# Attention block with two norms and a ternary layer: values stored with columns of ones, one product per head, another layout of the scratch, and a reordered tail

### What is the reference?

```python
qkv = einsum('bsi,oi->bso', x, W_qkv)            # x: [4, 4096, 1024], 16 heads of 64
Q, K, V = split into heads; Q, K = rope(Q), rope(K)
scores = einsum('bhqd,bhkd->bhqk', Q, K) / sqrt(64), causal
attn = softmax(scores); o = einsum('bhqk,bhkd->bhqd', attn, V)
x = layernorm(x + einsum('bsi,oi->bso', o, W_o))
x_int = clip(round(x / scale), -127, 127)         # ternary layer with quantized activations
x = layernorm(x + einsum('bsi,oi->bso', x_int * scale, W_ternary) + bias)
```

### Which lines change?

The value scratch holds, per pair of heads and key tile, 192 columns: 64 of head 0, 64 of ones, 64 of head 1. One product with 128 of these columns gives values and sums of one head, in a bank of its own. Both banks are copied to SBUF, and the logarithm reads the copy. The scratch of keys and queries has the half index inside the row, so that one transfer loads each. There are 4 buffers for rotated keys and 6 for y. The tail runs four projections in a row, over 8 banks, with a part of the norms and of the quantizing on ScalarE. The first load of the rotation tables is issued one weight load earlier. Norms in the loop are done two steps later.

```diff
@@ order of the pieces behind the loop, banks
-PIECES += _ff(11) + _o(12) + _o(13) + _t(12) + _ff(12) + _t(13)
-for _g in range(14, NT):
-    PIECES += _o(_g) + _ff(_g - 1) + _t(_g)
-PIECES += _ff(NT - 1)
+PIECES += _ff(11) + _o(12) + _o(13) + _o(14) + _o(15) + _t(12) + _ff(12) + _t(13) + _ff(13)
+PIECES += _t(14) + _ff(14) + _t(15) + _ff(15)
+TAIL = NOVER + 2
+BANK = [p % 2 if p < TAIL else (2 + p - TAIL) % 8 for p in range(len(PIECES))]
+banks = [pFl[0], pFl[1], half(pSC[0], 0), half(pSC[0], 1), half(pSC[1], 0), half(pSC[1], 1), pAS[0], pAS[1]]
@@ scratch
-    k_scr = ap(nc.dram_tensor("k_scr", [4, 2, 128, S], BF16, kind="Internal"))
-    v_scr = ap(nc.dram_tensor("v_scr", [NPAIR, 128, NKT, 128], BF16, kind="Internal"))
-    q_scr = ap(nc.dram_tensor("q_scr", [4, 2, 128, 2048], BF16, kind="Internal"))
+    k_scr = ap(nc.dram_tensor("k_scr", [4, 128, 2, S], BF16, kind="Internal"))
+    v_scr = ap(nc.dram_tensor("v_scr", [NPAIR, 128, NKT, 192], BF16, kind="Internal"))
+    q_scr = ap(nc.dram_tensor("q_scr", [4, 128, 2, 2048], BF16, kind="Internal"))
-            krot = [sbp(f"krot{i}", [128, 1024], BF16) for i in range(2)]
+            krot = [sbp(f"krot{i}", [128, 1024], BF16) for i in range(NROT)]
@@ pool_prog
-            wkload(2)
             csload(0)
+            wkload(2)
             wkload(3)
             csload(1)
@@ kv_load
-                for b in range(4):
-                    h, e = b // 2, b % 2
-                    r = slice(((j % 2) * 2 + h) * 32, ((j % 2) * 2 + h + 1) * 32)
-                    sy.dma_start(out=k_run[bi][b * 32:(b + 1) * 32, 0:n * 128],
-                                 in_=k_scr[j // 2, e, r, 0:n * 128]).then_inc(s_kr[bi], 16)
-                    ...
+                rows = slice((j % 2) * 64, (j % 2) * 64 + 64)
+                sy.dma_start(out=k_run[bi][:, 0:n * 128],
+                             in_=k_scr[j // 2, rows, :, 0:n * 128].rearrange("p e c -> (p e) c")
+                             ).then_inc(s_kr[bi], 16)
+                ...
@@ av
                 if n == 0:
                     te.wait_ge(s_vr[bi], 16 * (it // 2 + 1))
                     if it >= 1:
-                        te.wait_ge(s_cp, it)
-                        te.wait_ge(s_ln, it)
+                        te.wait_ge(s_cp, 2 * it)
...
                     for hh in range(2):
-                        te.matmul(pAV[hh * 64:(hh + 1) * 64, c0:512],
-                                  v_run[bi][:, t * 128 + hh * 64:t * 128 + (hh + 1) * 64],
-                                  exp_b[u % 4][:, hh * 512 + off:hh * 512 + off + nc_],
-                                  tile_position=(0, hh * 64), **place)
-                    for hh in range(2):
-                        mm = te.matmul(pSM[hh * 64:(hh + 1) * 64, c0:512], ones_v[:],
-                                       exp_b[u % 4][:, hh * 512 + off:hh * 512 + off + nc_],
-                                       tile_position=(0, hh * 64), **place)
+                        w0 = t * 192 + hh * 64
+                        mm = te.matmul(pAS[hh][:, c0:512], v_run[bi][:, w0:w0 + 128],
+                                       exp_b[u % 4][:, hh * 512 + off:hh * 512 + off + nc_], **place)
@@ act_prog
             def tail(it):
-                sc.wait_ge(s_av, UNIT0[it + 1])
                 if it >= 1:
-                    sc.wait_ge(s_an, it)
-                sc.activation(recb[:], pSM[:], ACTF.Ln).then_inc(s_ln, 1)
-                sc.wait_ge(s_ln, it + 1)
+                    sc.wait_ge(s_an, 2 * it)
+                for hh in range(2):
+                    sc.wait_ge(s_cp, 2 * it + hh + 1)
+                    sc.activation(recb[hh * 64:(hh + 1) * 64, :], avs[(1 - hh) * 64:(2 - hh) * 64, hh * 512:(hh + 1) * 512],
+                                  ACTF.Ln).then_inc(s_ln, 1)
+                sc.wait_ge(s_ln, 2 * it + 2)
                 sc.activation(recb[:], recb[:], ACTF.Exp, scale=-1.0).then_inc(s_rec, 1)
...
+            for g in range(12, NT):
+                rstd_after(PIDX[("O", g, 1, 0)])
+                tail_norm(g, 0)
+                if g >= 14:
+                    take(PIDX[("T", g - 2, 0, 0)])
+                if g >= 13:
+                    tail_quant(g - 1)
+            tail_quant(NT - 1)
+            for g in range(12, NT):
+                if g + 2 < NT:
+                    take(PIDX[("T", g + 2, 0, 0)])
+                rstd_after(PIDX[("F", g, 1, 0)])
+                if g < NT - 1:
+                    tail_norm(g, 1)
@@ dve_prog
             def copy_av(it):
                 v.wait_ge(s_av, UNIT0[it + 1])
                 if it >= 1:
-                    v.wait_ge(s_an, it)
-                v.tensor_copy(avc[:], pAV[:]).then_inc(s_cp, 1)
+                    v.wait_ge(s_an, 2 * it)
+                    v.wait_ge(s_ln, 2 * it)
+                for hh in range(2):
+                    v.tensor_copy(half(avs, hh), pAS[hh][:]).then_inc(s_cp, 1)
@@ scale_av
-                v.tensor_tensor(attn_n[:, cols], avc[:], recb[:], ALU.mult).then_inc(s_an, 1)
+                for hh in range(2):
+                    r = slice(hh * 64, (hh + 1) * 64)
+                    v.tensor_tensor(attn_n[r, cols], avs[r, hh * 512:(hh + 1) * 512], recb[r, :], ALU.mult).then_inc(s_an, 1)
@@ norms in the loop
-                    else:
-                        norm_after(p - 1)
+                for p in (DONE[s - 3] if s >= 3 else []):
+                    norm_after(p)
```

More of the change, by code:

```diff
@@ L65 @@
     ITEM0.append(ITEM0[-1] + NITEM[_p[0]])
+TAIL = NOVER + 2
+BANK = [p % 2 if p < TAIL else (2 + p - TAIL) % 8 for p in range(len(PIECES))]
+BEFORE = [max((r for r in range(p) if BANK[r] == BANK[p]), default=None) for p in range(len(PIECES))]
 UPFRONT = 80
@@ L85 @@
 LAST_ROT = [max(n for n, r in enumerate(ROT) if r[1] == i) for i in range(NCH)]
+TAILN = [(g, 0) for g in range(12, NT)] + [(g, 1) for g in range(12, NT - 1)]
 ROT_P = [PIDX[(kind, i, q, 1 if kind == "K" else 0)] for kind, i, q in ROT]
@@ L131, in build_nc @@
         k_run = [sb(f"k_run{i}", [128, S], BF16) for i in range(2)]
-        v_run = [sb(f"v_run{i}", [128, NKT * 128], BF16) for i in range(2)]
+        v_run = [sb(f"v_run{i}", [128, NKT * 192], BF16) for i in range(2)]
         q_run = [sb(f"q_run{i}", [128, 512], BF16) for i in range(2)]
@@ L135, in build_nc @@
         recb = sb("recb", [128, 512], F32)
-        avc = sb("avc", [128, 512], F32)
+        avs = sb("avs", [128, 1024], F32)
+        bias_row = avs[0:1, :]
         pSC = [ps(f"pSC{i}", [128, 1024], F32) for i in range(2)]
-        pAV = ps("pAV", [128, 512], F32)
-        pSM = ps("pSM", [128, 512], F32)
+        pAS = [ps(f"pAS{i}", [128, 512], F32) for i in range(2)]
         pFl = [ps(f"pFl{i}", [128, 512], F32) for i in range(2)]
@@ L153, in build_nc @@
             rsin = sbp("rsin", [128, 1024], BF16)
-            krot = [sbp(f"krot{i}", [128, 1024], BF16) for i in range(2)]
-            v_stg = [sbp(f"v_stg{i}", [128, 4 * 1024], BF16) for i in range(2)]
+            krot = [sbp(f"krot{i}", [128, 1024], BF16) for i in range(NROT)]
+            v_stg = [sbp(f"v_stg{i}", [128, 4 * 1536], BF16) for i in range(2)]
         w_oT = sb("w_oT", [128, 8 * 1024], BF16)
         w_fT = sb("w_fT", [128, 8 * 1024], BF16)
-        y = [sb(f"y{i}", [128, 1024], F32) for i in range(4)]
+        y = [sb(f"y{i}", [128, 1024], F32) for i in range(NY)]
         uf = [sb(f"uf{i}", [128, 1024], F32) for i in range(2)]
@@ L185, in build_nc, with bank_of @@
         half = lambda b, h: b[:, h * 512:(h + 1) * 512]
+        banks = [pFl[0], pFl[1], half(pSC[0], 0), half(pSC[0], 1), half(pSC[1], 0), half(pSC[1], 1), pAS[0], pAS[1]]
+        def bank_of(p):
+            return banks[BANK[p]][:, :]
         def wait_taken(e, p):
@@ L272, in kv_load @@
                     last = 2 * sl + 1
+                    for b in range(NROT):
+                        sy.wait_ge(s_kst[b], 16 * (8 // NROT) * (last + 1))
                     for b in range(2):
-                        sy.wait_ge(s_kst[b], 16 * 4 * (last + 1))
                         sy.wait_ge(s_vst[b], 16 * (sl + 1))
@@ L296, in xo_load @@
                         sy.wait_ge(s_vst[b], 16 * 4)
-                        sy.wait_ge(s_kst[b], 16 * 32)
-                sy.dma_start(out=y[g % 4][:], in_=x_own[g * 128:(g + 1) * 128, :]).then_inc(s_xo[g % 4], 16)
+                    for b in range(NROT):
+                        sy.wait_ge(s_kst[b], 16 * 64 // NROT)
+                sy.dma_start(out=y[g % NY][:], in_=x_own[g * 128:(g + 1) * 128, :]).then_inc(s_xo[g % NY], 16)
             def out_store(g):
                 sy.wait_ge(s_yo, g + 1)
-                sy.dma_start(out=out[g * 128:(g + 1) * 128, :], in_=y[g % 4][:]).then_inc(s_out[g % 4], 16)
+                sy.dma_start(out=out[g * 128:(g + 1) * 128, :], in_=y[g % NY][:]).then_inc(s_out[g % NY], 16)
             def out_moves(p):
@@ L308, in out_moves @@
                 kind, g, h, _ = PIECES[p]
-                if kind == "F" and h == 0 and 4 <= g + 2 < NT:
```

(89 more changed lines are left out.)

75 lines of the change are left out of this document (36 added, 39 removed).

### What does the profiler show before the change?

The page is one execution under the profiler, slowest core; times in us unless marked ns, Lnnn a source line. Parts: engine busy times, 40 slices in busy tenths (PEclk is TensorE's granted clock), DMA queues, the critical chain, the costliest instruction groups (busy, mean ns, idle before and its releaser), DMA issues.

```text
span 972.9 us, 18983 instructions; the slowest of 8 cores (962.6 to 972.9 us)
## 1 busy us (share of the span) xinstructions
PE 882.0 (91%) x6052; PEld 366.2 (38%) x6052; DVE 411.5 (42%) x863; ACT 614.9 (63%) x789; POOL 20.8 (2%) x42
## 2 busy tenths in 40 slices
PE   3949999987999999999999997999999999998674
PEld 1415554433443343334533332333333333333231
DVE  1223432564445344423444334344443444443665
ACT  1213333665777777777777777578888888887111
POOL 4000000000000000000000000000000000000000
PEclk9979999998999999999999999899999999999788
DMA  9976545734382337223374627031441432301211
GB/s 130 143 153 152 142 117 129 163 93 128 100 164 72 109 105 181 66 76 120 99 144 136 162 98 214 25 93 44 136 136 44 136 75 97 120 26 44 87 46 63
DMA packets 52802, 106.20 MB, mean 109 GB/s; under 512 B 7011, under 2 KB 37859, under 8 KB 49124
## 3 DMA queue, kind: packets, MB, share of 16 engines
q1 hardware_dynamic: 47236, 83.92, 29.5%
q0 software_dynamic: 5472, 21.07, 13.5%
HBM read 96.67 MB, written 29.36 MB: 130 GB/s over the span
## 4 chain that ended last, share of the span: by engine, by line
PE 76%; DMA 7%; DVE 6%; ACT 5%; issue 4%; SPq 1%; POOL 0%; DVEq 0%; ACTq 0%; POOLq 0%
PE pSC L415 14%; PE pAV L438 14%; PE pFl L375 11%; PE pSM L443 11%; PE pFl L371 7%; PE pFl L396 6%; PE pFl L383 6%; PE pFl L387 5%; ACT exp_b L514 4%; DMA cs_b<-sinb 3%; DMA k_scr<-krot 2%; DMA q_run<-q_scr 1%; PE pFl L400 1%; DMA q_scr<-krot 1%; PE pFl L393 1%
## 5 line engine op out<-in xcount | busy, mean ns | idle before, releaser
L514 ACT ACTIVATE exp_b<-pSC 128x1024 bf16<-128x1024 f32 (+2 forms) x576 | 517.2, 951 | 158.5 <-PE pSC L415 158.3
L438 PE MATMUL pAV<-exp_b,v_run 128*64 128x512 bf16 (+7 forms) x1280 | 221.4, 355 | 16.1 <-DVE avc L650 7.7
L443 PE MATMUL pSM<-exp_b,ones_v 128*64 128x512 bf16 (+7 forms) x1280 | 212.6, 344 | 0.0
L415 PE MATMUL pSC<-q_run,k_run 64*128 64x512 bf16 (+7 forms) x1280 | 181.0, 347 | 13.8 <-DMA q_run<-q_scr 6.5
L371 PE MATMUL pFl<-x_T,w_k 128*128 128x512 bf16 x512 | 125.4, 387 | 13.9 <-DMA x_T<-x_kvT 12.0
L375 PE MATMUL pFl<-w_v,x_T 128*128 128x512 bf16 x512 | 125.3, 387 | 12.7 <-ACT kraw L474 12.7
L438 PEld LDWEIGHTS pAV<-exp_b,v_run 128*64 128x64 bf16 x1280 | 73.8, 109 | 118.2 <-issue 89.3
L415 PEld LDWEIGHTS pSC<-q_run,k_run 64*128 64x128 bf16 x1280 | 57.5, 93 | 154.8 <-issue 150.3
L396 PE MATMUL pFl<-w_fT,xqT 128*128 128x512 bf16 x256 | 76.6, 414 | 11.9 <-DVE xqT L605 6.6
L443 PEld LDWEIGHTS pSM<-exp_b,ones_v 128*64 128x64 bf16 x1280 | 72.8, 110 | 24.2 <-issue 0.7
L375 PEld LDWEIGHTS pFl<-w_v,x_T 128*128 128x128 bf16 x512 | 45.7, 99 | 81.2 <-issue 36.5
(11 more groups left out here) (54 smaller groups left out, 442.6 us busy)
## 6 DMA issues: line engine op xcount, KB each, us to landing
x_T<-x_kvT POOLq DMA_DIRECT2D x8, 1024.0 KB, 9.5
k_scr<-krot SPq DMA_DIRECT2D x32, 256.0 KB, 2.6
v_scr<-v_stg SPq DMA_DIRECT2D x8, 1024.0 KB, 5.1
y<-x_own SPq DMA_DIRECT2D x16, 512.0 KB, 5.0
k_run<-k_scr SPq DMA_DIRECT2D x32, 256.0 KB, 4.1
v_run<-v_scr SPq DMA_DIRECT2D x8, 1024.0 KB, 6.6
out<-y SPq DMA_DIRECT2D x16, 512.0 KB, 2.9
k_run<-k_scr SPq DMA_DIRECT2D x32, 192.0 KB, 3.4
```

Of the source, the lines that this page charges most:

```text
L415: mm = te.matmul(pSC[u % 2][:, e * 512 + off:e * 512 + off + nc_], k_run[bi][r, t * 128:(t + 1) * 128], q_run[bi][r, c0:512], start=True, ...
L438: te.matmul(pAV[hh * 64:(hh + 1) * 64, c0:512], v_run[bi][:, t * 128 + hh * 64:t * 128 + (hh + 1) * 64], exp_b[u % 4][:, hh * 512 + off:hh ...
L443: mm = te.matmul(pSM[hh * 64:(hh + 1) * 64, c0:512], ones_v[:], exp_b[u % 4][:, hh * 512 + off:hh * 512 + off + nc_], tile_position=(0, hh ...
L514: sc.activation(exp_b[u % 4][:].rearrange("p (e c) -> p e c", e=2)[:, :, 0:w], pSC[u % 2][:].rearrange("p (e c) -> p e c", e=2)[:, :, 0:w] ...
```

### How fast was the old version?

| what | before |
|---|---|
| median of 3 runs | 975.21 us |
| profiled execution: its time, and its span on the slowest core | 974.39 us, 972.9 us |
| spans of the 8 cores | 962.6 to 972.9 us |
| busy: PE, DVE, ACT, POOL | 91%, 42%, 63%, 2% |
| PE busy, 800 to 900 us; ACT busy there | 96.28 us; 81.78 us |
| exponential of a unit (L514) | 951 ns |
| DVE copy of a bank, 128x512 (L591) | 689 ns |
| chain of waits that ended last, by engine | PE 76%, DMA 7%, DVE 6%, ACT 5%, issue 4% |
| mean rate of DMA | 109 GB/s |

### What was expected?

TensorE was taken to bound the attention loop, busy 96%. 975 - 25 (value product) + 18 (iterations' ends) - 22 (tail) - 5 (start) - 3 (single loads) = 938 us, expected between 918 and 960 us.

### What happened to the run time?

Run time went down by 2.8%.

| what | before | after |
|---|---|---|
| median | 976.38 us (5 runs; 975.21 us in the 3 known at the prediction) | 949.03 us |
| ratio to the kernel before, 95% interval | | 0.9721 [0.9695, 0.9747] |
| instructions of PE | | 4772, 1280 fewer |

A forecast was written before the change was run, and what follows sets the result against it.

The forecast's parts named there:

- the value product: Attention loop: four full products replace eight half-width ones, 25 us saved over 288 steps against some 18 us at iterations' ends.
- the start: Before the loop: earlier rotation-table load and four rotation buffers take about 5 us off PE's 12.7 us wait for ScalarE's copy.
- the tail: After the loop: four projections over eight banks, ScalarE taking half of the norms, 46 us against 68, 22 us less.
- the single loads for keys and queries: Loads of keys and queries, one transfer each: perhaps 3 us saved.
- a gain of 25 us over 288 steps: Attention steps: one change of tiling and some issue go, about 0.1 us per step.
- a loss of 18 us at 32 iterations' ends: Iterations' ends: VectorE copies two banks, ScalarE runs two logarithms where each did one; 0.6 us more per iteration.
- the four projections: Part of the new tail's 46 us: projections in a row over eight banks, 14 us.
- tile 11: Part of the new tail's 46 us: second layer of this tile, about 4 us.
- the transposes with the second layer: Part of the new tail's 46 us, after the projections: 18 us, listed behind a separate 4 us.
- The strongest way to the other side: Loop: full products save nothing, each iteration's end stalls TensorE over 1 us, its clock falling: 990 us; slower given 0.05.

### Why the prediction came within its range, with its terms mis-sized

The kernel took 949 us where 938 us was forecast, 27 us less than before in place of 37. The direction and the range held. The terms did not all hold: the value product, forecast as a net gain of 7 us, was a loss of 7 us; the start, forecast at 5 us, gave up to 16 us; the tail gave 18 us of 22; the single loads for keys and queries, forecast at 3 us, did not show. That the sum came within 11 us is in part luck: 14 us too much for the product stand against 11 us too little for the start.

**Main cause.** The time came down through the tail and the start. With the tail of before put back alone the kernel took 967.5 us (ratio 0.991 against 0.9721 of the changed kernel: 18 us), and with two buffers for rotated keys in place of four alone it took 965.6 us (0.9889: 16 us). With the two column-tiled products, the single copy and the single logarithm put back alone it took 942.1 us (0.9646: 7 us faster). 18 + 16 - 7 is 27 us, the measured gain. That the parts add up so well is luck: each was timed with the others in place, and set against 946.15 us, the middle of the changed kernel's three lower times, they are 21, 19 and -4 us, 36 us together against a gain of 29 us.

**The step that failed: the balance of the value product.** The prediction set a gain of 25 us over 288 steps against a loss of 18 us at 32 iterations' ends, 0.6 us each. Its mechanisms were both right, and both sizes were off. Four full products took 0.87 us where eight half-width ones took 0.99 us. But a step did not become 0.12 us shorter: over ten usual steps in a row it was 2.30 us against 2.36 us, 0.06 us, since part of what PE gained went into longer gaps in the score products, where the second pair waits for the exponentials two units back. That makes 18 us, not 25. And at an iteration's end the next exponentials started 3.87 us after the last ones, against 3.05 us with two products: two logarithms over 64 partitions took 1.28 us, one over 128 took 0.60 us. The two steps behind that end took 6.36 us against 5.54 us, 0.8 us more. Set against usual steps, which became shorter by 0.06 us each, that is 0.95 us more, by this 30 us over 32 ends, not 18. The two together give a loss of 12 us; the run with the two products put back shows one of 4 to 7 us, so this account overstates it, and by what was not followed. PE's wait for exponentials rose from 5.4 us in 17 places to 31.9 us in 73.

TensorEngine Tiling (Array Packing) of the Trainium skill says under "Key Properties" that a change of tiling mode drains TensorE. The trace fits that: behind the last pair of column-tiled products a full one starts 0.31 to 0.32 us later (561.18 to 561.50 us in the trace of the kernel before), behind a full product after 0.22 us; that the gap is the drain is not shown. ScalarE: Activation LUTs of the Trainium skill, "Rules for kernel authors", prices an activation whose bias is read as an operand of one value per partition at some 0.3 us and 0.83 ns per element, with no term for partitions; by that, an estimate, a logarithm of 512 columns takes 0.72 us over 64 partitions as over 128. The trace agrees on the shape (0.63 and 0.60 us) and is lower in size; these logarithms are given no such bias.

**That it is ScalarE's list was shown in two runs.** Both leave out the second head's logarithm in every iteration, so that this head is not normalised; they show where time goes and are no kernels to use. With both of VectorE's copies still waited for, 946.3 us is no difference clear of the noise (0.9687 [0.9662, 0.9712] against 0.9721 [0.9695, 0.9747]), since ScalarE then stood 0.41 us waiting for the second copy. With the remaining logarithm behind the first copy alone, the next exponentials came after 3.22 us and the kernel took 934.3 us, 13 us less than the changed kernel and some 6 us less than with two products (0.9584 against 0.9646; these two intervals do overlap, 0.9527 to 0.964 and 0.9623 to 0.9669). That run still has the full product, VectorE's second copy and second multiplication, and the wider value rows. So none of these made the loss by itself; what the full product puts on ScalarE's list at an iteration's end did, the second logarithm and the wait for the second copy together.

**The start.** The prediction named the rotation tables and the four buffers together, for 5 us. With the tables put back late alone the kernel took 948.8 us (0.9747 [0.9695, 0.98]), no difference that can be seen, and PE did not wait there. With two buffers alone, VectorE's third rotation waited 13.7 us for the store of the first, PE waited 10.3 us before its first V piece, and the clock granted from 20 to 60 us was 0.88 instead of 1.00, so that the next V pieces took 15.3 us instead of 14.0 us. With four buffers VectorE still waits for a store (9.7 us before the fifth rotation, with the tables put back late), but four rotations are done by then and PE does not stand still. The prediction counted on 5 us of a wait of 12.7 us; the whole wait fell away, and the clock came back with it.

**The tail.** The prediction had 46 us from the product of tile 11 to the end, against 68 us before, 22 us less. Measured from the same product it was 53 us with the new tail (887.45 to 940.5 us on one core, with the tables put back late) and 69 us with the tail of before put back, 16 us less; from the start of the last value products, 5 us earlier, 58 us against 74 us. Of the forecast's parts, the four projections took the 14 us that it gave them; tile 11 took 5.3 us for 4, its first eight products at a lower clock (3.3 us, granted 0.66 from 886 to 891 us, against 1.9 us for the next eight), and the transposes with the second layer took 27 us for 22. The forecast had no waits in these 22 us, and 7 us of them stayed: 3.1 us behind the first transpose and 1.4 us behind each of the others. The forecast's reading of the tail before, PE busy barely half of it, was low: it was busy 44.5 of the 68 us, 65%, at a mean granted clock of 0.80.

**The single loads** for keys and queries, forecast at 3 us, did not show: PE waited 6.7 us for queries on core 2, against 5.9 and 6.5 us on two cores before, and this wait went from 2.4 to 11.0 us over cores of the experiments, all of which have the single loads. They were not tried alone, and neither were the 6 buffers for y and the later norms in the loop. The strongest way to the other side, full products that save nothing and over 1 us lost at each end, was in part what happened in the loop, with nearly 1 us lost at each end; the tail and the start outweighed it.

### What carries over to other kernels?

Price a merged matrix product by what its new output layout asks of the engines that read it: here 0.06 us per step was won on TensorE, and 0.8 us lost at the end of each iteration, in ScalarE's list, because the sums of two heads came to lie in different partitions and needed a logarithm each. In an engine that works through its list in order, shortening one operation gives nothing back if the next wait in the list takes its place, so look at when the following useful operation starts. A wait that a profile puts down to one engine's copy can stem from a store several links further back (here TensorE's wait for ScalarE's copy, from the wait of VectorE for a store of rotated keys); follow it to the buffer that is reused.

### What did the runs show of the hardware?

A logarithm of 512 columns took 0.63 us over 64 partitions (read from SBUF) and 0.60 us over 128 (read from PSUM), and the exponential for the reciprocal, over 128 partitions read from SBUF, 0.63 us as well. VectorE's multiplication of 512 columns took 0.69 us over 64 partitions as over 128. During the first 60 us, in which the DMA engines are busy throughout (share 1.03 from 20 to 60 us), a rotated tile's buffer came free only some 25 us after it was filled (29.5 to 54.1 us with two buffers), where the median from issue to landing of these stores over the span of that run was 3.5 us. With an idle stretch of TensorE of 10 us at the start (47.5 to 57.7 us, two buffers) its granted clock was 0.66 from 47 to 57 us, 0.50 from 57 to 60 us, the lower of its two levels (1.2 GHz), and 1.00 again from 64 us on; over 20 to 60 us it was 0.88. Without that stretch it was 1.00 there.
